# Macaron block with a state-space layer: operations of three engines reordered, one decay state moved from SBUF to PSUM

### What does this kernel compute?

```python
# x: (16, 256, 128), fp32; 256 inner channels (2 x 128), 16 states, 352 hidden columns
def ffn(x):                      # both inputs of each product rounded to FP4 in blocks of 16
    gate, up = fp4_linear(x, w_gate), fp4_linear(x, w_up)
    return fp4_linear(silu(gate) * up, w_down)
def fp4_quant_dequant(x):        # per block of 16
    scale = max(max(abs(xb)) / 6.0, 1e-12)
    return GRID[searchsorted(MID, abs(xb / scale))] * sign(xb) * scale
def attn(x):
    xi, z = split(x @ in_proj_w.T)
    xc = silu(conv(xi, conv_w) + conv_b)
    dt_raw, B, C = split(xc @ x_proj_w.T)
    dt = softplus(dt_raw @ dt_proj_w.T + dt_proj_b)
    dA = exp(dt * A)             # per channel and state
    dBx = dt * xc * B
    h = dA_t * h + dBx_t         # scan over the 256 steps
    y = sum over states of h * C
    return ((y + xc * D) * silu(z)) @ out_proj_w.T
x = x + 0.5 * ffn(layernorm(x))
x = x + attn(layernorm(x))
x = x + 0.5 * ffn(layernorm(x))
```

### Which lines change?

Four things are edited. On VectorE, both rounding steps of x, the scales of h and the statistics of f are placed between scan (5, 0) and the product dBx of chunk 6, and tile 0 of h is multiplied after scan (2, 0). State (1, 1) of dA leaves the SBUF tiles for the two PSUM banks, so that the bank order becomes (0, 0), (0, 1), (1, 0), (1, 1), (3, 1), (4, 1), and so on. On ScalarE, fill (1, 1) stands where (3, 1) was, and fill (4, 1) stands behind the gate block. On GpSimd, the per-block products and the norm arithmetic of f come ahead of the hC product of the same step, and those of p behind it.

```diff
--- before.py
+++ after.py
@@ -40,7 +40,7 @@
     NC = NS // CN
     GC = 2
     NG = NC // GC
-    AHEAD_STATES = [(1, 1), (2, 0), (2, 1), (3, 0), (4, 0)]
+    AHEAD_STATES = [(2, 0), (2, 1), (3, 0), (4, 0)]
     BANK_STATES = [(c, j) for c in range(NC) for j in range(CN) if (c, j) not in AHEAD_STATES]
     RING = 4
     AHEAD = 5
@@ -217,7 +217,6 @@
                 self.i, self.n, self.par = i, i % RING, i % 2
                 self.start, self.head, self.body, self.end = (tiles(i - q) for q in range(4))

-                self.last_start = i == NSEQ
                 self.last_head = i == NSEQ + 1
                 self.last_body = i == NSEQ + 2

@@ -382,28 +381,26 @@
             def iteration(k):
                 i = k.i
                 for c in range(NC):
-                    if c == 7 and k.norm:
-                        layer_norm(p_mv, p_rstd, p_shift, 0, TS, "p", norms(i))
                     if c == 6 and k.fresh:
                         a, b = k.fresh
                         by_block(x_xn[:, a:b], x_q[:, a:b], x_sc[:, a:b], (b - a) * XB, "x_round", feeds(i - 1), "x_quant")
-                    if k.has_chunk(c - 1):
-                        hC_chunk(k, c - 1)
                     if c == 0 and k.end:
                         a, b = k.end
                         by_block(h_xn[:, a:b], h_q[:, a:b], h_sc[:, a:b], (b - a) * HB, "h_round", feeds(i - 3), "h_quant")
+                    if c == 6 and k.body:
+                        a, b = k.body
+                        wait_past(pool, "h_trans", feeds(i - 3) * NF)
+                        by_block(h_xn[:, a:b], h[:, a:b], h_inv[:, a:b], (b - a) * HB, "h_inv", feeds(i - 2), "h_norm")
+                    if c == 6 and k.start:
+                        layer_norm(f_mv, f_rstd, f_shift, *k.start, "f", feeds(i))
+                    if k.has_chunk(c - 1):
+                        hC_chunk(k, c - 1)
+                    if c == 7 and k.norm:
+                        layer_norm(p_mv, p_rstd, p_shift, 0, TS, "p", norms(i))
                     if c == 1 and k.fresh:
                         a, b = k.fresh
                         wait_past(pool, "x_trans", feeds(i - 2))
                         by_block(x_xn[:, a:b], f_n[:, a:b], x_inv[:, a:b], (b - a) * XB, "x_inv", feeds(i - 1), "x_norm")
-                    if c == 6 and k.last_start:
-                        layer_norm(f_mv, f_rstd, f_shift, *k.start, "f", feeds(i))
-                    if c == 6 and k.body:
-                        a, b = k.body
-                        wait_past(pool, "h_trans", feeds(i - 3) * NF)
-                        by_block(h_xn[:, a:b], h[:, a:b], h_inv[:, a:b], (b - a) * HB, "h_inv", feeds(i - 2), "h_norm")
-                    if c == 7 and k.start and not k.last_start:
-                        layer_norm(f_mv, f_rstd, f_shift, *k.start, "f", feeds(i))

             def quantize():

@@ -522,8 +519,8 @@
                 dA(k, 1, 0)
                 dA_ahead(k, 3, 0)
                 dA_ahead(k, 4, 0)
+                dA(k, 1, 1)
                 dA(k, 3, 1)
-                dA(k, 4, 1)


                 if k.prep:
@@ -542,7 +539,7 @@
                     magnitude(x_m[:, ha:hb], x_xn[:, ha:hb], "x", feeds(i - 1))
                 if k.body or k.prep:
                     nc.scalar.preload_act_table_set(LN_EXP)
-
+                dA(k, 4, 1)

                 if k.prep:
                     act.wait_ge(S["bc_ps"], pr)
@@ -615,7 +612,6 @@
                 if k.norm:
                     normalize(p_n, x1[(n + 2) % RING], p_rstd, p_shift, 0, TS, "p", norms(i))
                 dA(k, NC, 0)
-                dA_ahead(k, NC + 1, 1)
                 dA_ahead(k, NC + 2, 0)
                 if k.norm:
                     act.wait_ge(S["n_trans"], norms(i))
@@ -783,8 +779,8 @@
                     scales(x_am[:, a:b], x_sc[:, a:b], x_inv[:, a:b], "x", F)
                 scan_state(k, 1, 1)

+                scan_state(k, 2, 0)
                 h_tile(k, 0)
-                scan_state(k, 2, 0)
                 dBx_chunk(k, 3)
                 h_tile(k, 1)
                 if k.tail:
@@ -813,24 +809,27 @@
                                             apply_absolute_value=True).then_inc(S["h_amax"], 1)

                 scan_state(k, 5, 0)
-                dBx_chunk(k, 6)
                 if k.fresh:
                     add_big(x_xn[:, a:b], x_m[:, a:b], x_q[:, a:b], "x", F)
+                if k.fresh:
+                    take_big(x_m[:, a:b], x_q[:, a:b], "x", F)
+                if k.body:
+                    wait_past(dve, "h_quant", feeds(i - 3))
+                    scales(h_am[:, ba:bb], h_sc[:, ba:bb], h_inv[:, ba:bb], "h", BF)
+                if k.start:
+                    if sa == 0:
+                        dve.wait_ge(S["x_in"], 16 * feeds(i))
+                    if k.tail:
+                        dve.wait_ge(S["x2_ok"], tails(i))
+                    stats(fx[n], f_bn, f_mv, sa, sb, "f", feeds(i))
+                dBx_chunk(k, 6)
                 if k.prep:

                     dve.wait_ge(S["sp_one"], pr)
                     nc.vector.scalar_tensor_tensor(sp_lost[:], a_ps[:], -1.0, sp_exp[:], ALU.add, ALU.subtract
                                                    ).then_inc(S["sp_lost"], 1)
-                if k.fresh:
-                    take_big(x_m[:, a:b], x_q[:, a:b], "x", F)
                 scan_state(k, 5, 1)
-                if k.body:
-                    wait_past(dve, "h_quant", feeds(i - 3))
-                    scales(h_am[:, ba:bb], h_sc[:, ba:bb], h_inv[:, ba:bb], "h", BF)
-
-                if k.last_start:
-                    dve.wait_ge(S["x2_ok"], tails(i))
-                    stats(fx[n], f_bn, f_mv, sa, sb, "f", feeds(i))
+

                 scan_state(k, 6, 0)
                 dBx_chunk(k, 7)
@@ -848,12 +847,6 @@
                 dBx_chunk(k, 8)
                 if k.body:
                     add_big(h_xn[:, ba:bb], h_m[:, ba:bb], h_q[:, ba:bb], "h", BF)
-                if k.start and not k.last_start:
-                    if sa == 0:
-                        dve.wait_ge(S["x_in"], 16 * feeds(i))
-                    if k.tail:
-                        dve.wait_ge(S["x2_ok"], tails(i))
-                    stats(fx[n], f_bn, f_mv, sa, sb, "f", feeds(i))
                 if k.body:
                     take_big(h_m[:, ba:bb], h_q[:, ba:bb], "h", BF)
                 scan_state(k, 7, 1)
```

### What does the profiler show before the change?

One profiled execution on the slowest core, in us unless ns is written; L12 is line 12 of the kernel. 1 busy time (PEld: TensorE's weight loads), 2 busy tenths in 40 slices (PEclk: granted clock), 3 DMA queues, 4 the chain that ended last, 5 costly groups with the idle time before them and its releaser, 6 DMA issues. The chain is left out here.

```text
span 783.1 us, 9674 instructions
## 1 busy us (share of the span) xinstructions
PE 582.0 (74%) x3095; PEld 440.6 (56%) x3095; DVE 702.1 (90%) x1014; ACT 524.6 (67%) x1167; POOL 549.4 (70%) x382
## 2 busy tenths in 40 slices
PE   2666787878776969596887869695969878756765
PEld 1354565655564748474665647484747557636544
DVE  7434999999999999999999999999999999999632
ACT  3547777777666767768676667677685768783443
POOL 4332878687668777868778687878687887788522
PEclk9969898989898979899898989798998979988776
DMA  3005153332231514233323315141332324430000
GB/s 84 1 7 178 50 166 98 131 122 102 99 120 55 177 54 150 80 110 122 102 75 106 126 56 175 54 155 69 110 115 108 93 68 153 136 115 8 1 13 15
DMA packets 30063, 73.58 MB, mean 94 GB/s; under 512 B 3291, under 2 KB 13628, under 8 KB 30012
## 3 DMA queue, kind: packets, MB, share of 16 engines
q1 hardware_dynamic: 29024, 72.53, 28.1%
q10 hardware_dynamic: 988, 0.43, 0.2%
HBM read 70.33 MB, written 2.62 MB: 93 GB/s over the span
## 5 line engine op out<-in xcount | busy, mean ns | idle before, releaser
L379 POOL TENSOR_TENSOR hC<-hs,BC 128x1024 f32<-128x1024 f32 x128 | 345.9, 2703 | 42.7 <-DVE hs L750 40.5
L750 DVE TENSOR_TENSOR_SCAN hs<-dA_ps,dBx 128x512 f32<-128x512 f32 x176 | 211.2, 1207 | 0.0
L476 ACT ACTIVATE dA_ps<-dt,negA 128x255 f32<-128x255 f32 x352 | 152.8, 472 | 62.4 <-DVE hs L750 62.3
L919 PE MATMUL y_ps<-ident,hC 128*128 128x128 f32 x1024 | 138.2, 283 | 26.1 <-POOL hC L379 26.0
L730 DVE TENSOR_TENSOR dBx<-BC,dtx_ps 128x1024 f32<-128x1024 f32 x128 | 153.0, 1195 | 0.0
L919 PEld LDWEIGHTS y_ps<-ident,hC 128*128 128x128 f32 x1024 | 120.6, 146 | 43.4 <-POOL hC L379 34.1
L750 DVE TENSOR_TENSOR_SCAN hs<-dA_sb,dBx 128x512 f32<-128x512 f32 x80 | 101.2, 1287 | 0.0
L933 PE MATMUL f_ps<-wguT,xqT 128*128 128x352 f32 x64 | 40.6, 731 | 75.8 <-ACT xc L535 75.1
L371 POOL TENSOR_TENSOR x_xn<-x_q,x_sc 128x256 f32<-128x256 f32 (+1 forms) x22 | 18.2, 828 | 79.1 <-DVE x_q L655 79.1
L1057 PE MATMUL f_ps<-wdT,hqT 128*128 128x128 f32 (+1 forms) x384 | 60.4, 298 | 14.5 <-ACT hqT L512 14.5
L476 ACT ACTIVATE dA_sb<-dt,negA 128x255 f32<-128x255 f32 x160 | 68.5, 496 | 0.0
(11 more groups left out here) (152 smaller groups left out, 1201.8 us busy)
## 6 DMA issues: line engine op xcount, KB each, us to landing
BC<-bc_rows SPq DMA_DIRECT2D x64, 1024.0 KB, 5.6
fx<-in_L_attn_x_dram SPq DMA_DIRECT2D x16, 128.0 KB, 2.1
out_dram<-yo SPq DMA_DIRECT2D x16, 128.0 KB, 1.9
bc_rows<-bc SPq DMA_DIRECT2D x16, 32.0 KB, 1.5
in_raw<-in_L_attn_in_proj_w_dram ACTq DMA_DIRECT2D x1, 256.0 KB
sg<-in_L_ffn_w_down_dram SPq DMA_DIRECT2D x1, 176.0 KB, 3.7
sg<-in_L_ffn_w_gate_dram SPq DMA_DIRECT2D x1, 128.0 KB, 3.5
sg<-in_L_ffn_w_up_dram SPq DMA_DIRECT2D x1, 128.0 KB, 4.0
```

The source lines that it names most:

```text
L379: nc.gpsimd.tensor_tensor(hC[b][:], hs[b][:], C.unsqueeze(2).to_broadcast([P, CN, NH, L]), ALU.mult).then_inc(S["hC_ok"], 1)
L476: last = nc.scalar.activation(dst[:, hh, 1:L], dt[p][:, hh, 1:L], ACT.Exp, scale=negA[:, hh, s:s + 1])
L750: nc.vector.tensor_tensor_scan(hs[s][:, j].rearrange(flat), dA.rearrange(flat), dBx[c % 2][:, j].rearrange(flat), 0.0, ALU.mult, ALU.add). ...
L919: last = nc.tensor.matmul(y_ps[:, t, hh * P:(hh + 1) * P], hC[c % RING][:, j, hh, t * P:(t + 1) * P], ident[:], is_transpose=True, start=F ...
```

### How long did it take before?

| what | value |
|---|---|
| time, median of 3 runs | 784.73 us (783.83 to 785.08) |
| the profiled execution: its time, its span | 784.9 us, 783.1 us |
| busy: VectorE, TensorE, GpSimd, ScalarE | 702.1, 582.0, 549.4, 524.6 us |
| VectorE busy in the stretch 409 to 452 us | 42.91 of 43.00 us |
| same hC product in two successive iterations starts at | 383.49 and 426.51 us |
| granted TensorE clock, mean | 0.888 |

### What was expected?

VectorE, busy 42.91 of 43.00 us an iteration, was taken to set the pace, with ScalarE's 12.4 us chain to gate tile 1 staying; 1.06 us less in about 14 full iterations is 15 us, giving 770 us, range 759 to 783.

### Did it help?

The kernel now needs 1.5% less time.

The changed kernel takes 773.44 us (median of 4 runs, 773.05 to 773.90), against 784.59 us (4 runs) for the kernel before in the same comparison. The ratio is 0.9849, with a 95% interval of 0.9834 to 0.9863: 1.5% faster. The profiled execution took 773.9 us, with a span of 772.1 us and a mean granted TensorE clock of 0.882 (before 0.888).

A forecast was written before the change was run, and what follows sets the result against it.

The forecast's parts named there:

- the wait in the first rounding: VectorE's first rounding of h: 1.06 us of waiting for a GpSimd product in each full iteration was expected to go.
- the later place of the rounding: VectorE: statistics of f, about 1.3 us, now come ahead, so the rounding of h starts later against the hC product.
- the scales of x are no gain: VectorE's scales of x: about 1.7 us of waiting shrinks, but turns into waiting for a gate tile, so not counted.
- ScalarE's chain to gate tile 1: ScalarE from the end of scan (7, 1) to gate tile 1: 12.4 us, five fills ahead of its gate block, stays.
- its strongest way to a slower end: Norm p on GpSimd caught behind both roundings of h, 3.2 us; fills 1 us late, 792 us; chance of slower 0.14.
- how the sum is spread: Whole kernel: 1.06 us less in each of about 14 full iterations, 15 us in all.

### Why was the prediction right in its total, and where it was wrong?

The prediction was 770 us, 759 to 783, faster with a chance of 0.79; measured were 773.44 us, from 784.59. In what follows a fill is one dA state that ScalarE computes, norm p is the layer norm whose small arithmetic GpSimd does and which ScalarE then applies, gate tiles 0 and 1 are the first two of the four that ScalarE computes in its gate block and VectorE waits for, and the nine full iterations are those in which all four tiles of h are done.

**Main cause.** The change makes the kernel 1.5% faster because the moved operations (a) take VectorE's waits for GpSimd out, and because the rest of the change keeps VectorE from giving all of that back in waits for gate tiles. (a): the first rounding of h falls from 2.65 to 1.61 us and the scales of x from 1.6 to 1.9 us to 0.17 us, and in the nine full iterations VectorE is busy 19.9 us less. With (a) alone the kernel took 786.4 us, since VectorE then waited 2.29 us an iteration for gate tile 0. With everything but (a) it took 781.6 us, so that (a) is worth 8 us on top of the rest.

The rest has two uses. (b) Fill (4, 1) behind the gate block leaves ScalarE nine instead of ten fills between its application of norm p and gate tile 0, 12.34 us instead of 13.14, and that run now sets the pace. (c) A hold of scan (2, 0), which reads two operands from SBUF, by a GpSimd product no longer comes on top of the wait for gate tile 0. With (a) and (b) but without (c) it does, 2.31 us for a scan of 1.2 us, and the kernel took 791.3 us. The change avoids it twice. With the scan put ahead of that wait and state (1, 1) left in SBUF the kernel took 768.5 us, though the scan still takes 2.02 us: most of these fall in time in which VectorE would have waited for tile 0 anyway. With the scan behind the wait and (1, 1) in PSUM it took 777.2 us, as the product is over when the scan starts. With both, as changed, it takes 773.4 us. Beside the new place of the scan, state (1, 1) in PSUM is therefore a loss of 4 to 5 us (ratios 0.9849 and 0.9802, with intervals that do not touch). No run took (b) alone out of the changed kernel. Of the 11.2 us that the change gives, the nine full iterations hold 3.1; for the rest the cause is shown for one piece only (see how the sum is spread).

**Right: the wait in the first rounding goes.** Predicted was that the rounding waits 1.06 us for a GpSimd product and that this goes. It went. With the norm arithmetic of p put back ahead of the product, the rounding took 2.60 to 2.84 us again in eight of the nine full iterations and the kernel 781.5 us. What the prediction named as the reason, the later place of the rounding, is not enough by itself; GpSimd's product also has to start promptly, ahead of norm p. The Trainium skill, page "SBUF — State Buffer", section "Who interferes with whom", says that a VectorE instruction with two SBUF inputs and a GpSimd instruction that reads SBUF exclude each other for a whole instruction, and that the one that starts first wins. The rows of this case agree, for the rounding (2.84 against 1.61 us) and for the scan (2.31 against 1.22 us); the product had started 1.0 and 1.1 us ahead of them.

**Right: the scales of x are no gain.** The 1.7 us of waiting in them were predicted to turn into waiting for gate tiles. VectorE stood idle for 1.08 us ahead of tile 0 and 1.32 us ahead of tile 1 in an iteration of 43.4 us, where before it had waited at most 0.3 us ahead of tile 0 and 0.2 us ahead of tile 1.

**Wrong: where ScalarE's chain to gate tile 1 starts.** This is the step that failed. The prediction let this chain of 12.4 us start at the end of scan (7, 1), the last of a sequence, as before the change, and said that it stays. Its length does stay, 12.3 us from fill (0, 1) to the end of gate tile 1 (11.3 us in the iterations in which tile 1 comes early, see below). Its start does not: after the change ScalarE's run starts at the application of norm p, whose last GpSimd step is held for 1.10 us (0.2 us of work) by the first rounding of h, and fill (0, 1) comes 0.8 us after scan (7, 1). So 0.8 of the 1.06 us are lost again. An estimate from these rows is 43.0 - 1.06 + 0.8 = 42.7 us for a full iteration; the second of the nine, in which gate tile 1 came 3.0 us after tile 0 as before the change, took 42.9 us. The prediction had a late norm p as its strongest way to a slower end, caught behind both roundings and 792 us; it happened behind one rounding. Two fills moved into ScalarE's 3.1 us wait for norm p took the changed kernel to 758.8 us, and one more fill behind the gate block to 760.3 us. Both act on ScalarE's list alone and on nothing that VectorE does, so that this run limits the changed kernel is shown, not argued.

**Wrong: how the sum is spread.** The sum was 1.06 us in each of 14 full iterations, 15 us. The nine full ones should have given 9.5 us of that and gave 3.1, 0.34 us each; the others should have given 5.3 us and gave 7.9, of which 4.1 ahead of the nine and 3.8 behind. That the total is near is luck: the two errors are of opposite sign. One piece behind the nine can be read. GpSimd's product of h with its inverse scales used to stand behind norm arithmetic that waits for VectorE's statistics, and started 3.1 us after the scales were ready; it now starts 0.2 us after them, and the time from the block maximum of h ahead of it to the next falls from 14.4 to 11.6 us. It was 11.6 us with the moved operations alone too, and 14.3 us with everything but them. What shortens the other iterations outside the nine was not tried.

**Not foreseen: TensorE's clock at gate tile 1.** The prediction held the 3.0 us from gate tile 0 to tile 1 for part of the fixed chain. In the changed kernel it is 3.0 us when the two gate products run at granted clock 0.50, and 1.9 to 2.0 us when they run mostly at the higher level (0.87 in the iteration measured). From the third of the nine to the eighth the two take turns, so that full iterations last 43.4 and 41.8 us. TensorE had been idle for 3.09 us ahead of the slow products and 2.27 us ahead of the fast ones. With state (1, 1) back in SBUF it was idle for 0.94 us, the granted clock was 1.00, tile 1 follows by 1.7 to 1.9 us in all nine full iterations, and seven of them last 41.8 us. That the clock makes the difference between 768.5 and 773.4 us is inferred from these rows; no run changed the clock alone.

### What carries over to other kernels?

When a profile shows an engine as 99% busy, compare instructions of the same size: 2.65 against 1.59 us meant waiting inside an instruction. Before such a wait is priced, follow the next engine's list from where it last waited, not from where the old critical path entered it: here a 0.2 us GpSimd operation in a new place moved that point. Test the parts of a reordering in pairs as well as alone, since here the moved operations alone were worth nothing, with the fill behind the gate block they cost 6 us, and with scan (2, 0) ahead of gate tile 0 besides they gave 16.

### What did the runs show of the hardware?

- A scan of 128x512 that reads dA from SBUF is held by a running GpSimd product (2.31 and 2.02 us instead of 1.2), while scans with dA in PSUM took at most 1.23 us in the changed kernel. The reciprocal of the scales of h, with one SBUF input, took 0.70 us in both kernels although a GpSimd product ran over it.
- The scales of x, a TENSOR_SCALAR of 128x32 in fp32 with one input tile in SBUF, took 1.90 us beside a GpSimd product and 0.17 us without one.
- The exclusion works both ways: GpSimd's product of x took 1.78 us when an SBUF scan had just started (with state (1, 1) in SBUF), and 1.06 us beside a PSUM scan.
- The same pair of fp32 gate products (128x352) takes about 2.7 us at granted clock 0.50 and 1.4 us at 1.00, and which of the two it gets changed from iteration to iteration with nothing changed in the program's order.
